# Seven of the 64 products of u and B from VectorE and ScalarE/TensorE to GpSimd

## Chip, cores and metric

One core of a Trainium2 chip. The metric is the device time of one execution in microseconds (us), the median of several runs. TensorE multiplies matrices into PSUM, VectorE, ScalarE and GpSimd work on elements, and SyncE issues most of the transfers (DMA) between DRAM and SBUF. GpSimd works in SBUF only.

## What is computed

A block of three parts on x of shape (8, 64, 16, 16): a gated convolution, a state space mixer that runs over the 256 positions of an image in both directions, and a mixture of 16 experts. The change lies in the mixer. For each direction (f and b, with 128 inner channels and 16 states) it computes

```python
dt = jax.nn.softplus(dbc[..., :DT_RANK] @ dt_proj_w.T + dt_proj_b)
Bm = dbc[..., DT_RANK:DT_RANK + D_STATE]
Cm = dbc[..., DT_RANK + D_STATE:]
A = -jnp.exp(A_log)
dA = jnp.exp(dt[..., None] * A)
dBu = dt[..., None] * Bm[:, :, None, :] * xs[..., None]
_, hs = jax.lax.associative_scan(combine, (dA, dBu), axis=1)   # h = dA * h + dBu
y = jnp.einsum('blds,bls->bld', hs, Cm) + xs * Dvec
```

Below, u is dt * xs. The product of the title is u times one row of B, spread over the 128 channels.

## The kernel before, in words

The kernel has three stages. The first (to about 93 us) is the convolution block, the normalisation and the projections. The second, the state stage (93 to 295 us), is the one that changes. The third is the experts.

The state stage consists of 64 units, numbered m. A unit is one state of one direction and one half of the tokens: 128 channels by 1024 tokens. Four phases of 16 units (`ph = m // 16`) go through the two halves of the forward direction, then of the backward one. Each unit passes through the engines in the same order:

- ScalarE computes the decay, exp(dt * A), into one of four places in SBUF (`state`, L588, exponential L604). It may start when scan m-4 is done. Where a place is used for the first time in a direction its start column is cleared first (L603).
- The product of u and B is made in one of two ways, which the string `KINDS` (L42) picks for each unit. For a unit of kind "D" TensorE spreads the B row over the channels into PSUM (L874), and VectorE multiplies it by u in place (L1252). For a unit of kind "A" ScalarE scales a transposed copy of u by columns of B (`scale_u`, L616, eight instructions at L622), and TensorE transposes the result into PSUM (L870, eight transposes). Both kinds take turns in two places of PSUM (`PA`), each free again when the scan that read it is done. There are 26 D and 38 A units. A third kind, "P", is in the code, but no unit has it.
- VectorE runs the scan (`scan`, L1243, instruction L1259): decay from SBUF, product from PSUM, result into one of three buffers. Scan m waits for GpSimd's product m-3.
- GpSimd multiplies the scan's result by the C row (`product`, L426, instruction L432). The C row comes by a DMA of 512 KB from DRAM (L363), which SyncE issues when product m-4 is done.
- TensorE adds that product to the sum over states in PSUM (`add_state`, L884, L888).

The order on each engine is written out by hand. TensorE's order is: spread of m (`spread`, L862), then the sum of m-3. After unit 9 of a phase it transposes the u of the next phase (`turn_u`, L804) into `third`, the first half of the PSUM tensor `PB`; ScalarE copies it out in unit 11. At a phase's start TensorE opens a new sum with D * xs (L943) when VectorE has gated the old one (L1268, after the third scan of the phase). ScalarE's order is: the scalings for m+1, if that is an A unit, then the decay of m. VectorE puts the dt addition (L1204) after the third scan and the forming of u (L1210) after the sixth scan of phases 0 to 2, both for the phase to come, with both inputs in SBUF. In phase 3 the output projection (units 52 to 55), normalisation and routing of the first token half are worked in between the scans (L1363 to L1376, with ScalarE's square at unit 57 and root at unit 59).

For a P unit the code before already has: a transfer of the B row to SBUF (L371), issued behind the C row of unit c-2, where c is the P unit; GpSimd's product of u and that row in SBUF (`shared_dbu`, L434, instruction L443), ahead of its state product of c-2; and the decay in PSUM in place of SBUF (L591). Units below `LAST_THIRD` = 50 have the decay in `third`, later ones in one of the two places of `PA`.

Of the kernel before, what the change touches and what calls it, by code (L numbers as in the profile page):

```python
# [35 lines left out]
OUT_AT = (52, 53, 54, 55)  # L36
BANK = 512
SPLIT = 3
UNITS = 4 * NS
PART_AT = (2, 5)  # L40
TURN_U, COPY_U = 9, 11
KINDS = ("DDADAADADAADADAA"  # L42
         "DADAADADAADADAAD"
         "ADADAADADAADADAA"
         "DAADADAADAADAAAD")
SHARED = tuple(m for m, kind in enumerate(KINDS) if kind == "P")
SCALED = tuple(m for m, kind in enumerate(KINDS) if kind == "A")
LAST_THIRD = 50
# [23 lines left out]
def hybrid_block(nc, x, consts, wpack, rows, kband, kband3, dtw, w12, w3, bcd, drows, out):  # L72
    with ExitStack() as ctx:
# [3 lines left out]
        def sem(name):  # L77
            return ctx.enter_context(nc.semaphore(name))
# [155 lines left out]
        s_b, s_dA, s_dbu, s_h, s_prod, s_sum, s_y = [sem(n) for n in (  # L234
            "b_spread", "decay", "dbu", "scanned", "hc_product", "state_sum", "y_gated")]
# [18 lines left out]
        def place(b, t):  # L254

            return (BH * (t // 4) + b) * BANK + (t % 4) * P
# [14 lines left out]
        def zeroed(m):  # L271

            return KINDS[m] == "P" or not any(KINDS[c] != "P" and c % 4 == m % 4 for c in range(m // 32 * 32, m))

        places = []
        for c, kind in enumerate(KINDS):
            places.append(2 if kind == "P" and c < LAST_THIRD else sum(at < 2 for at in places) % 2)
# [5 lines left out]
        def slot_of(m):  # L283

            return third if place_of(m) == 2 else PA[:, place_of(m) * HALF:(place_of(m) + 1) * HALF]

        def same_place(m):

            earlier = [c for c in range(m) if place_of(c) == place_of(m)]
            return earlier[-1] if earlier else None  # L290

        def thirds(end):

            return [m for m in SHARED if m < min(end, LAST_THIRD)]

        def products(m):

            return sum(KINDS[c] == "D" for c in range(m))

# [162 lines left out]
        def _(act):  # L462
# [125 lines left out]
            def state(ph, s, m):  # L588
                d, hf = ph // 2, ph % 2
                decay = dA[:, m % 4, :]  # L590
                if KINDS[m] == "P":  # L591
                    decay = slot_of(m)
# [108 lines left out]
        def _(pe):  # L701
# [160 lines left out]
            def spread(ph, s, m):  # L862
                d, c0 = ph // 2, (ph % 2) * HALF
                slot = slot_of(m)
                if KINDS[m] != "P" and same_place(m) is not None:
                    pe.wait_ge(s_h, same_place(m) + 1)
                if KINDS[m] == "A":
                    for t in range(TILES):
                        pe.wait_ge(s_scl, TILES * SCALED.index(m) + t + 1)
                        last = nc.tensor.transpose(slot[:, t * P:(t + 1) * P], scl[SCALED.index(m) % 2][:, t * P:(t + 1) * P], ident)  # L870
                    last.then_inc(s_b, 1)
                elif KINDS[m] == "D":
                    for q in range(2):
                        last = nc.tensor.matmul(slot[:, q * BANK:(q + 1) * BANK], sel[:, s, :],  # L874
                                                bc[:, d, c0 + q * BANK:c0 + (q + 1) * BANK], start=True, stop=True)
                    last.then_inc(s_b, 1)
                if m in OUT_AT:
                    out_proj_tile(OUT_AT.index(m))
                elif m == 61:
                    turn_xf(0)  # L880
                elif m == 62:
                    logits(0)
# [9 lines left out]
            def out_proj_tile(t):  # L892

                for b in range(BH):
                    g = (t % 4) * BH + b
                    for d in range(2):
                        if d == 1:
                            pe.wait_ge(s_y, 5 + t // 4 * 2 + (b if t >= 4 else 1))
                        last = nc.tensor.matmul(side[:, g * CH:(g + 1) * CH], zs[:, d, place(b, t):place(b, t) + P], outT[:, d, :],
                                                start=(d == 0), stop=(d == 1), skip_group_check=True)  # L900
                last.then_inc(s_o, 1)
# [7 lines left out]
            def turn_xf(h):  # L909
                pe.wait_ge(s_xf, h + 1)  # L910
                for t in range(4 * h, 4 * h + 4):
                    last = nc.tensor.transpose(side[:, (t % 4) * P:(t % 4 + 1) * P], tmpA[:, t * P:(t + 1) * P], ident)
                last.then_inc(s_xfT, 1)

            def logits(h):
                pe.wait_ge(s_xfsb, h + 1)
                for t in range(4 * h, 4 * h + 4):
                    last = nc.tensor.matmul(side[:, (t % 4) * BH * NE:(t % 4 + 1) * BH * NE], xfT[:, t * P:(t + 1) * P], gw,
                                            start=True, stop=True)
                last.then_inc(s_lgt, 1)  # L920
# [8 lines left out]
            for ph in range(4):  # L929
                d, c0 = ph // 2, (ph % 2) * HALF  # L930
                pe.wait_ge(s_bcs[d][ph % 2], 16 * 2 * SPLIT)
                for s in range(NS):
                    m = NS * ph + s
                    spread(ph, s, m)
                    if s < LAG and ph:
                        add_state(m - LAG, s == LAG - 1)
                    if s == (LAG if ph else 0):
                        if m == 0:
                            pe.wait_ge(s_z, 2)
                        for q in range(2):  # L940
                            if ph:
                                pe.wait_ge(s_y, 2 * ph - 1 + q)
                            nc.tensor.matmul(PB[:, HALF + q * BANK:HALF + (q + 1) * BANK], Ddiag[:, d, :],  # L943
                                             xs[:, d, c0 + q * BANK:c0 + (q + 1) * BANK], start=True, stop=False,
                                             skip_group_check=True)
                    if s >= LAG:
                        add_state(m - LAG, False)
                    if s == TURN_U and ph < 3:
                        turn_u(ph + 1)
# [550 lines left out]
```

## Time and profile before

| | us |
|---|---|
| median of 3 runs | 405.19 (404.98 to 407.33) |
| the profiled execution | 406.42 |
| its span, first to last instruction | 403.3 |
| VectorE busy | 313.7 (78% of the span) |
| TensorE busy (matmuls) | 345.8 (86%) |
| ScalarE busy | 248.7 (62%) |
| GpSimd busy | 203.5 (50%) |

The chain of work that ended last passes through TensorE for 46% of the span, VectorE 19%, ScalarE 15% and GpSimd 5%. The mean granted clock of TensorE is 0.96 of full speed. Busy times are sums over stages with different limits, so the state stage has to be read by itself. In the rows PE is TensorE, PEld its weight loads, DVE VectorE, ACT ScalarE, POOL GpSimd and SPq the queue of SyncE; L1259 is line 1259 of the kernel.

### The profile page before, as it was taken

What the parts mean: (1) busy time and instruction counts of PE and PEld (TensorE: products, weight loads), DVE (VectorE), ACT (ScalarE), POOL (GpSimd) and SP (SyncE); (2) the same over time, 40 slices, a digit from 0 to 9 for tenths busy, and PEclk for the clock granted to TensorE, in tenths of its full rate; (3) what the DMA queues carried; (4) which work ended last, traced back from release to release, by engine and by line L of the source; (5) the groups of instructions that cost most, each with busy time, mean ns of one, the idle gap of its engine ahead of it and who ended that gap; (6) DMA issues with size and microseconds to landing.
All of it is one profiled execution on the core that took longest, in us unless ns stands there. A gap on an engine that the chain in (4) does not pass through costs nothing.

```text
span 403.3 us, 4788 instructions
## 1 busy us (share of the span) xinstructions
PE 345.8 (86%) x1602; PEld 169.4 (42%) x1602; DVE 313.7 (78%) x334; ACT 248.7 (62%) x484; POOL 203.5 (50%) x113
## 2 busy tenths in 40 slices
PE   1589699655989969899799998996999999999993
PEld 0557643222544525454255454644435323332330
DVE  2967524647999998999999998897984867856563
ACT  1335143989969995699686998479342453343331
POOL 2400000104879975889678897765623333344443
PEclk9999699968899989999899999998999999999999
DMA  9400001245446553465834654444036222052221
GB/s 171 137 1 2 2 0 33 68 131 160 150 166 201 195 181 129 154 208 182 276 129 162 205 208 164 165 136 126 35 128 166 77 80 71 18 179 96 89 78 26
DMA packets 26311, 49.27 MB, mean 122 GB/s; under 512 B 9312, under 2 KB 13408, under 8 KB 26288
## 3 DMA queue, kind: packets, MB, share of 16 engines
q1 hardware_dynamic: 23520, 47.59, 36.4%
q10 hardware_dynamic: 2768, 1.39, 1.8%
q8 instruction: 12, 0.20, 0.2%
q14 instruction: 11, 0.09, 0.1%
HBM read 47.00 MB, written 1.18 MB: 119 GB/s over the span
## 4 chain that ended last, share of the span: by engine, by line
PE 46%; DVE 19%; ACT 15%; issue 12%; POOL 5%; DMA 1%; POOLq 0%; SPq 0%; DVEq 0%; ACTq 0%
PE PA L955 14%; PE PB L979 7%; ACT scl L622 6%; PE PB L888 6%; DVE arena L1259 4%; DVE hst L1259 4%; ACT arena L604 4%; PE PA L870 3%; POOL arena L432 3%; PE PB L943 2%; POOL prod L432 2%; DVE PA L1252 2%; PE PA L800 2%; PE PB L800 2%; PE PB L785 2%
## 5 line engine op out<-in xcount | busy, mean ns | idle before, releaser
L1259 DVE TENSOR_TENSOR_SCAN arena<-arena,PA 128x1024 f32<-128x1024 f32 x43 | 97.3, 2277 | 6.6 <-ACT arena L604 3.4
L888 PE MATMUL PB<-arena,cst 128*128 128x512 f32 x168 | 82.2, 613 | 0.0
L458 POOL TENSOR_TENSOR xsb<-xsb,arena 128x512 f32<-128x512 f32 x32 | 40.7, 1271 | 61.8 <-DVE arena L1391 61.6
L604 ACT ACTIVATE arena<-dt,Aneg 128x1020 f32<-128x1020 f32 x64 | 71.1, 1145 | 0.0
L432 POOL TENSOR_TENSOR arena<-arena 128x1024 f32<-128x1024 f32 x22 | 53.8, 2450 | 32.0 <-DVE arena L1259 31.1
L677 ACT ACTIVATE dt<-PA 128x1024 f32<-128x1024 f32 x32 | 32.8, 1026 | 57.1 <-PE PA L955 57.1
L1384 DVE TENSOR_TENSOR dt<-dt,PA 128x1024 f32<-128x1024 f32 x32 | 39.1, 1221 | 28.1 <-ACT dt L677 27.4
L622 ACT ACTIVATE scl<-xin,row 128x128 f32<-128x128 f32 x152 | 46.7, 398 | 9.5 <-PE PA L870 9.5
L1259 DVE TENSOR_TENSOR_SCAN hst<-arena,PA 128x1024 f32<-128x1024 f32 x21 | 47.8, 2275 | 3.3 <-issue 1.8
L622 ACT ACTIVATE scl<-tmpA,row 128x128 f32<-128x128 f32 x152 | 46.6, 397 | 5.3 <-PE PA L870 5.3
L870 PE MATMUL PA<-cst,scl 128*128 128x128 f32 x304 | 41.5, 281 | 9.2 <-DVE arena L1259 5.5
L955 PE MATMUL PA<-xin,u 64*128 64x512 f32 x192 | 48.4, 618 | 0.6 <-DVE dt L1384 0.4
L870 PEld LDWEIGHTS PA<-cst,scl 128*128 128x128 f32 x304 | 35.3, 144 | 32.4 <-DVE arena L1259 14.2
L888 PEld LDWEIGHTS PB<-arena,cst 128*128 128x128 f32 x168 | 31.2, 198 | 25.8 <-issue 23.3
L888 PE MATMUL PB<-prod,cst 128*128 128x512 f32 x84 | 39.6, 594 | 0.0
L1252 DVE TENSOR_TENSOR PA<-u,PA 128x1024 f32<-128x1024 f32 x26 | 31.5, 1212 | 2.9 <-PE PA L874 2.9
L432 POOL TENSOR_TENSOR arena<-arena,xsb 128x1024 f32<-128x1024 f32 x11 | 26.0, 2360 | 12.7 <-DVE arena L1259 7.8
L421 POOL CAST xsb<-tmpB 128x512 bf16<-128x512 f32 x1 | 0.6, 612 | 55.6 <-DVE tmpB L1182 55.6
L955 PEld LDWEIGHTS PA<-xin,u 64*128 64x128 f32 x192 | 16.2, 185 | 29.7 <-ACT dt L677 15.6
L432 POOL TENSOR_TENSOR prod<-hst,arena 128x1024 f32<-128x1024 f32 x10 | 24.7, 2469 | 6.2 <-DVE hst L1259 6.2
L979 PE MATMUL PB<-dt,u 128*64 128x512 f32 x96 | 25.9, 618 | 0.5 <-DVE dt L1384 0.5
L432 POOL TENSOR_TENSOR arena<-arena,v 128x1024 f32<-128x1024 f32 x10 | 23.7, 2366 | 3.2 <-DVE arena L1259 2.9
(228 smaller groups left out, 426.6 us busy)
## 6 DMA issues: line engine op xcount, KB each, us to landing
arena<-bc_rows SPq DMA_DIRECT2D x32, 512.0 KB, 4.1
v<-bc_rows SPq DMA_DIRECT2D x16, 512.0 KB, 4.3
xsb<-bc_rows SPq DMA_DIRECT2D x16, 512.0 KB, 4.3
arena<-dispatch_rows SPq DMA_DIRECT2D x64, 128.0 KB, 3.0
u<-in_w SPq DMA_DIRECT2D x3, 512.0 KB, 4.6
arena<-in_kband ACTq DMA_DIRECT2D x2, 272.0 KB, 7.1
xsb<-in_x SPq DMA_DIRECT2D x2, 256.0 KB, 4.6
row<-in_rows SPq DMA_DIRECT2D x1, 512.0 KB, 5.4
```

The costliest lines, as they stand in the source:

```text
L432: nc.gpsimd.tensor_tensor(prod[k], hst[k], csb[m % CRING], ALU.mult).then_inc(s_prod, 1)
L458: nc.gpsimd.tensor_tensor(half_cols(acc, n // NE), half_cols(acc, n // NE), gb[:, n % 2, :], ALU.add).then_inc(s_acc, 1)
L604: nc.scalar.activation(decay_cols(decay, d), decay_cols(dt[:, d, hf * HALF:(hf + 1) * HALF], d), ACT.Exp, scale=Aneg[:, d, s]).then_inc(s_ ...
L622: nc.scalar.activation(scl[j % 2][:, t * P:(t + 1) * P], uT[ph % 2][:, t * P:(t + 1) * P], ACT.Copy, scale=bT[:, d, t % 4, at:at + 1]).the ...
L677: nc.scalar.activation(sil[:, n % 2, :], PA[:, 0:HALF], ACT.Silu).then_inc(s_sil, 1)
L870: last = nc.tensor.transpose(slot[:, t * P:(t + 1) * P], scl[SCALED.index(m) % 2][:, t * P:(t + 1) * P], ident)
L888: last = nc.tensor.matmul(PB[:, HALF + q * BANK:HALF + (q + 1) * BANK], ident, prod[k][:, q * BANK:(q + 1) * BANK], start=False, stop=stop ...
L955: last = nc.tensor.matmul(dst[:, b * BANK:(b + 1) * BANK], w[p0], xfT[p0, q * BANK:(q + 1) * BANK], start=True, stop=True)
L979: last = nc.tensor.matmul(PB[b * CH:(b + 1) * CH, HALF + k * BANK:HALF + (k + 1) * BANK], weights(n)[1], hid[:, k, b * BANK:(b + 1) * BANK ...
L1252: tt(slot, u[:, d, c0:c0 + HALF], slot, ALU.mult).then_inc(s_dbu, 1)
L1259: nc.vector.tensor_tensor_scan(scan_order(hst[m % HRING], d), scan_order(decay, d), scan_order(slot, d), 0.0, ALU.mult, ALU.add).then_inc( ...
L1384: tt(hid[:, n % 2, :], sil[:, n % 2, :], PA[:, HALF:2 * HALF], ALU.mult).then_inc(s_hid, 1)
```

## The change

`KINDS` gets seven P units: 6, 13, 21, 29, 37, 45 and 62. There are then 21 D and 36 A units. By phase the D units go from 7, 7, 6, 6 to 5, 5, 5, 6, the A units from 9, 9, 10, 10 to 9 each. Some units change places between D and A, units 18 and 19 and units 58 and 59 among them. The first six P units have their decays in `third`, unit 62 in `PA`. As the output projection writes into the second half of `third`, TensorE gets a wait ahead of it for the scan of the last unit that used that place (45).

```diff
-KINDS = ("DDADAADADAADADAA"
-         "DADAADADAADADAAD"
-         "ADADAADADAADADAA"
-         "DAADADAADAADAAAD")
+KINDS = ("DDADAAPADAADAPAA"
+         "DAADAPADAADAAPAD"
+         "DAADAPADAADAAPAD"
+         "DAADADAADADAAAPD")
 SHARED = tuple(m for m, kind in enumerate(KINDS) if kind == "P")
 SCALED = tuple(m for m, kind in enumerate(KINDS) if kind == "A")
 LAST_THIRD = 50
@@ spread @@
                 if m in OUT_AT:
+                    if m == OUT_AT[0]:
+                        pe.wait_ge(s_h, thirds(UNITS)[-1] + 1)
                     out_proj_tile(OUT_AT.index(m))
```

## Rows read from the trace of the kernel before

**Rows 1.** Busy time of each engine (and instructions) in the state stage.

```profile
core 0: us, PE busy (x) PEld busy (x) DVE busy (x) ACT busy (x) POOL busy (x), PEclk, DMA share, GB/s
93.00:295.00 202.00, 178.81 (x690) 95.70 (x690) 193.16 (x129) 165.37 (x385) 151.77 (x64) 0.96 0.48 164
```

**Rows 2.** VectorE's waits, state stage: us in total, times, longest.

```profile
DVE arena L1259 <- ACT arena L604: 3.4, 2, 2.7
DVE arena L1259 <- PE PA L870: 2.0, 3, 1.2
```

**Rows 3.** Groups by line: shapes, count | busy us, mean ns | idle before.

```profile
L1259 DVE TENSOR_TENSOR_SCAN arena<-arena,PA 128x1024 f32<-128x1024 f32 x43 | 97.3, 2277 | 6.6 <-ACT arena L604 3.4 <-PE PA L870 2.0 <-issue 0.6
...
L1252 DVE TENSOR_TENSOR PA<-u,PA 128x1024 f32<-128x1024 f32 x26 | 31.5, 1212 | 2.9 <-PE PA L874 2.9
```

**Rows 4.** VectorE's timeline, phase 0: start, duration (us), line, tile, count, [idle before].

```profile
103.52 4.46 DVE L1259 TENSOR_TENSOR_SCAN arena<-arena,PA 128x1024 f32<-128x1024 f32 x2
107.90 2.26 DVE L1259 TENSOR_TENSOR_SCAN hst<-arena,PA 128x1024 f32<-128x1024 f32 x1
110.07 1.56 DVE L1210 TENSOR_TENSOR u<-dt,xs 128x1024 f32<-128x1024 f32 x1
111.56 1.22 DVE L1252 TENSOR_TENSOR PA<-u,PA 128x1024 f32<-128x1024 f32 x1
112.81 4.46 DVE L1259 TENSOR_TENSOR_SCAN arena<-arena,PA 128x1024 f32<-128x1024 f32 x2
```

**Rows 5.** GpSimd's timeline at the same time.

```profile
105.88 2.36 POOL L432 TENSOR_TENSOR arena<-arena,xsb 128x1024 f32<-128x1024 f32 x1 [1.32 <-DVE arena L1259]
108.20 2.35 POOL L432 TENSOR_TENSOR arena<-arena 128x1024 f32<-128x1024 f32 x1
110.51 3.35 POOL L432 TENSOR_TENSOR prod<-hst,arena 128x1024 f32<-128x1024 f32 x1
```

**Rows 6.** TensorE's timeline at the same time, matmuls only.

```profile
108.97 0.60 PE L874 MATMUL PA<-bc,sel 96*128 96x512 bf16 x2
109.40 1.88 PE L888 MATMUL PB<-arena,cst 128*128 128x512 f32 x4
111.12 1.04 PE L870 MATMUL PA<-cst,scl 128*128 128x128 f32 x8
111.99 1.45 PE L888 MATMUL PB<-arena,cst 128*128 128x512 f32 x3
```

**Rows 7.** VectorE's timeline where phase 0 is gated; the last scan is unit 20.

```profile
147.48 1.26 DVE L1268 TENSOR_TENSOR zs<-PB,zs 128x512 f32<-128x512 f32 x2
148.66 2.43 DVE L1204 TENSOR_TENSOR dt<-dt,u 128x1024 f32<-128x1024 f32 x1
151.01 2.27 DVE L1259 TENSOR_TENSOR_SCAN arena<-arena,PA 128x1024 f32<-128x1024 f32 x1
154.51 2.29 DVE L1259 TENSOR_TENSOR_SCAN hst<-arena,PA 128x1024 f32<-128x1024 f32 x1 [1.23 <-PE PA L870]
```

**Rows 8.** GpSimd's timeline at the same time.

```profile
147.65 2.36 POOL L432 TENSOR_TENSOR arena<-arena,v 128x1024 f32<-128x1024 f32 x1 [0.95 <-DVE arena L1259]
```

**Rows 9.** VectorE's timeline in the tail: scans 56, 57, 59, 60 and 61.

```profile
264.63 2.29 DVE L1259 TENSOR_TENSOR_SCAN hst<-arena,PA 128x1024 f32<-128x1024 f32 x1
267.59 2.29 DVE L1259 TENSOR_TENSOR_SCAN arena<-arena,PA 128x1024 f32<-128x1024 f32 x1 [0.67 <-ACT arena L604]
...
275.77 2.29 DVE L1259 TENSOR_TENSOR_SCAN hst<-arena,PA 128x1024 f32<-128x1024 f32 x1 [1.76 <-issue]
...
279.62 2.28 DVE L1259 TENSOR_TENSOR_SCAN arena<-arena,PA 128x1024 f32<-128x1024 f32 x1
282.53 2.29 DVE L1259 TENSOR_TENSOR_SCAN arena<-arena,PA 128x1024 f32<-128x1024 f32 x1 [0.64 <-issue]
```

**Rows 10.** ScalarE's timeline in the tail: the scalings for units 58 and 62.

```profile
264.02 2.44 ACT L622 ACTIVATE scl<-xin,row 128x128 f32<-128x128 f32 x8
...
278.96 2.45 ACT L622 ACTIVATE scl<-xin,row 128x128 f32<-128x128 f32 x8
```

**Rows 11.** Transfers by line: count, KB each, median us from issue to landing.

```profile
v<-bc_rows SPq DMA_DIRECT2D x16, 512.0 KB, 4.3
```

## The prediction

> **What bounds the kernel now.** I read the busy time by stage first. The 64 units of the state stage take 202 us, half of the span, and in them VectorE is busy 193.16 us, TensorE 178.81, ScalarE 165.37 and GpSimd 151.77 [rows 1]. So VectorE is the bound, TensorE stands close behind it, and ScalarE and GpSimd have 37 and 50 us to spare. The list of waits then says who holds VectorE up in the 9 us that are left: mostly a decay of ScalarE (3.4 us in two waits, 2.7 in the longer) and a transposed product of TensorE (2.0 in three) [rows 2]. The groups by line give VectorE's work: scans of 2.28 us and, for a D unit, a product of 1.21 us [rows 3]. Last I read each engine's timeline in dense stretches for the pace, which is a little shorter than a duration because neighbours overlap. From the start of scan 3 at 103.52 two scans reach 107.90, 2.19 each; a product takes 1.25 to the scan behind it [rows 4]. GpSimd starts a product 2.36 after its scan started and takes 2.32 each [rows 4, 5]. TensorE takes 0.43 for the spread of a D unit, 1.72 for one unit's sum of states and 0.87 for the eight transposes of an A unit [rows 6].
>
> By these paces an A unit costs VectorE 2.19 and TensorE 2.59; a D unit 3.44 and 2.15; a P unit, which this change brings in, VectorE 2.19, TensorE 1.72 and GpSimd 4.64. The two engines balance in the mix, and a P unit relieves both at GpSimd's cost.
>
> **The change, part by part.** *Products of VectorE.* D units fall from 26 to 21, so five products go: 5 x 1.25 = 6.25 us off the engine that bounds, all of them in units 0 to 47.
>
> *Two units fewer on ScalarE and TensorE.* Each is eight scalings (2.44 us [rows 10]) and eight transposes (0.87). Except in the tail (below) neither ends a wait of VectorE, so I count nothing for them. The cover is the idle time of [rows 1]; without it GpSimd's lateness, next, would be felt more.
>
> *Seven products on GpSimd.* Each is one 128x1024 product of operands in SBUF, as the state product is: 2.32 us. It stands in GpSimd's queue ahead of the state product of unit c-2. Behind it wait the scan of c (for this product), the state product of c-2 and with it the scan of c+1 (three buffers), and TensorE's sum for c-2, which stands ahead of the spread of c+2. With zero at the start of scan c-3, and c-2 and c-1 both A units (29 and 45): the state product of c-3 runs from 2.36 to 4.68, the new one to 7.00, that of c-2 to 9.32. Scan c could start at 3 x 2.19 = 6.57 and waits until about 7.1 (0.1 for the hand-over, an estimate): 0.53. Scan c+1 could start at 9.29 and waits to 9.42: 0.13. The sum for c-2 then runs to about 11.2, the D spread of c+2 is ready at 11.83 and VectorE was free at 11.61: 0.22. Together 0.9, so 1.8 for the two. At 21 and 37 unit c-2 is a D: scan c cannot start before 4 x 2.19 - 2.19 + 1.25 = 7.82, so nothing. At 6 the forming of u (at 110.07) falls onto the same GpSimd instructions and holds the next one by 1.0 us: 3.35 instead of 2.35 [rows 4, 5]. With that I get 0.2 at scan 7, 0.2 at product 8 and 0.6 at scan 10, behind the transposes of u: 1.0. At 13 TensorE comes out of this late, and scan 15 waits 0.65. Unit 62 lies among routing work of VectorE. Waits in all: 1.0 + 0.65 + 1.8 = 3.45 us given back.
>
> *A wait taken away.* D moves from unit 18 to 19, behind the gating of phase 0. Today scan 20, an A unit, waits 1.23 us for TensorE there [rows 7]; the product of 19 now fills that time. 1.23 us gained.
>
> *Collisions of VectorE with GpSimd.* The dt addition at 148.66 has both inputs in SBUF, met a GpSimd product that ran from 147.65, and took 2.43 us [rows 7, 8], where GpSimd's own instruction kept its 2.36. The Trainium skill (SBUF — State Buffer, section "Who interferes with whom") says that a VectorE instruction with two SBUF inputs contends with a GpSimd instruction that reads SBUF, and that whoever issues first blocks the other. The rows agree in both orders (2.43 here, 3.35 above). A fuller GpSimd queue makes it the first comer more often. In phase 1 I find its instruction just begun when the addition comes, so that the pace there goes from 2.35 to 2.32 + about 1.0: 0.9 lost. For the three other such instructions of phases 1 and 2 I take 0.25 each, an estimate near the lower end of 0 to 1.0 (1.0 is what the one behind took after its wait): the forming of u that met GpSimd at 110.07 had a pace of 1.49 [rows 4], 0.24 over the product beside it. Together 1.65.
>
> *The scan of a P unit.* No row shows a scan with its decay in PSUM and its product in SBUF. From below the bound is today's pace, 2.19, as no reason is seen for less: one operand stays in SBUF and one in PSUM. From above it is 2.19 + 2.32, if the scan waits for GpSimd's instruction as the addition does. I take 2.19: the gating of y, also with one operand in each, ran at 147.48 in 0.63 us a half beside GpSimd's 2.36 us product, neither of them lengthened [rows 7, 8].
>
> *Decays in PSUM.* Seven more column clears and seven exponentials that write PSUM; no row of ScalarE writes there. From 0 up to the 5 us per P unit that its 37 idle us allow, this is hidden; I take nothing, since it runs some units ahead of the scan. TensorE's new wait ahead of the output projection at unit 52 is for scan 45, done seven units earlier: nothing. It would hold everything behind it on TensorE if GpSimd were that late.
>
> *B rows.* Each is 512 KB issued behind the C row of c-2, when the state product of c-6 ends, and needed three units later, at least 3 x 2.19 = 6.6 us. Such rows land in 4.3 us [rows 11]. Nothing taken; if two at once took twice that, some 2 us would show at each P unit.
>
> *The tail.* Units 58 and 59 change kinds, and 62 is P instead of A. Today the scaling for 58 at 264.02 stands ahead of the decay of 57, and scan 57 starts 2.96 us behind scan 56 instead of 2.19: 0.77 [rows 9, 10]. With 58 a D unit this goes. The wait ahead of scan 59 (1.76) ends on a chain through variance and root that starts with scan 57, so it moves along. The scaling for 62 at 278.96 stands ahead of the decay of 61, and scan 61 starts 2.91 behind scan 60: 0.72. With 62 P this goes too. 1.49 gained, carried through to the experts, whose first product waits for the last scans.
>
> *Sum.* 6.25 + 1.23 - 3.45 - 1.65 + 1.49 = 3.87 us. The profiled execution took 406.42 us with a span of 403.3, so it should become 402.5 and 399.4. Against the median of 405.19, which is 1.2 below the profiled execution, I forecast 401.3 us.
>
> **The rivals.** *The waits do not appear.* GpSimd's 50 idle us [rows 1] and the buffers between the engines take up the lateness: then only the gains count, 6.25 + 1.23 + 1.49 = 8.97, and the time is 396.2. For it speaks that the waits are all under 1 us; against it the sum above for a P unit behind two A units. About half-way, 398, is as likely as the end.
>
> *GpSimd becomes the bound.* Each new product costs VectorE as much in waits as it saves. Then what is left is the tail, 405.19 - 1.49 = 403.7. For it: a P unit takes GpSimd 4.64 us against VectorE's 2.19. Against it: over the stage 71 x 2.32 = 165 us fit into 202. The Trainium skill (GPSIMD Engine Reference, section "Performance versus the Vector engine") calls VectorE the rule for elementwise work and GpSimd about half as fast; 2.32 beside 1.25 agrees, and by that rule alone the move would lose.
>
> *Slower.* The P scans wait for GpSimd's port. The place is each of the seven scans: it comes on average in the middle of a GpSimd instruction, 1.16 us, and then holds GpSimd for 2.19, of which I let half come back through the next state product. 7 x (1.16 + 1.1) = 16 on top of the forecast: 417. It decides against the change from 3.87 / 7 = 0.55 us per P scan. Against it speak the gating rows; for it only that no such scan has run.
>
> **How the numbers follow.** Forecast 0.58 (its own range 399.5 to 403.0), no waits 0.19, GpSimd the bound 0.14, port 0.09. One per cent, 4.05 us or 401.1, is about what a measurement here tells from no change; the forecast lies on that line, so half of its chance, 0.29, counts as faster. Faster: 0.29 + 0.19 = 0.48. Within 1%: 0.29 and 0.12 of the bound case, 0.41. Slower: 0.09 and the 0.02 left, 0.11. The range reaches from 397.5, which cuts off the lower half of the no-wait case, to 404.5, which leaves out the port.
>
> **What would show it.** VectorE's products at line 1252 should number 21; scans should keep 2.28 us, in P units too; the wait of the scan for line 443 should come to about 1 us in two places; the wait of scan 20 for the transposes should be gone, and so should those of 57 and 61. The dt additions should show up to 3.3 us. I am wrong if P scans are longer than 2.3 us, if GpSimd's products run without a gap through whole phases, or if TensorE's waits on the state product grow past 1 us per P unit.

## The result and the profile after

| us | before | after |
|---|---|---|
| median of 22 executions each | 406.06 (404.72 to 408.44) | 404.37 (400.67 to 406.14) |
| ratio of after to before | | 0.9944, 95% from 0.9922 to 0.9966 |
| the profiled execution | 406.42 | 404.14 |
| its span | 403.3 | 402.2 |
| start of the first scan | 93.06 | 96.08 |
| first scan to start of the last scan, "the stage" below | 199.52 | 195.46 |
| from there to the end of the span | 110.67 | 110.66 |

The change gains 1.7 us by the medians and 2.3 by the ratio (0.0056 of 406.06); 3.9 was forecast. The profiled pair holds two things that cancel in part: the stage is 4.06 us shorter, nearly the forecast sum, but the first scan starts 3.02 later, in a part of the kernel that the change doesn't touch.

The groups by line of the changed kernel, VectorE and then GpSimd, in the columns of [rows 3] (lines behind the diff are two higher):

```profile
L1261 DVE TENSOR_TENSOR_SCAN arena<-arena,PA 128x1024 f32<-128x1024 f32 x38 | 85.8, 2274 | 6.3 <-ACT arena L604 3.5 <-PE PA L870 2.3
L1254 DVE TENSOR_TENSOR PA<-u,PA 128x1024 f32<-128x1024 f32 x21 | 25.5, 1215 | 4.3 <-PE PA L874 4.1
L1261 DVE TENSOR_TENSOR_SCAN arena<-PB,xnT 128x1024 f32<-128x1024 f32 x5 | 11.4, 2276 | 0.2
...
L443 POOL TENSOR_TENSOR xnT<-u,xnT 128x1024 f32<-128x1024 f32 x7 | 18.5, 2639 | 0.2 <-DMA xnT<-bc_rows 0.2
```

VectorE has 21 products left, 6.0 us less than in [rows 3]. A scan with its decay in PSUM (`PB,xnT`) takes 2276 ns, as every other. GpSimd's seven products cost it 18.5 us: five took 2.35 to 2.37 us each, and the two that run beside a dt addition 3.34 and 3.35.

TensorE's waits in the state stage (us in total, times, longest), of after:

```profile
PE PB L890 <- POOL arena L432: 5.5, 4, 2.6
PE PB L945 <- DVE zs L1270: 5.1, 3, 1.7
```

The same view of before:

```profile
PE PB L943 <- DVE zs L1268: 6.8, 3, 2.9
```

Before has no wait of TensorE for GpSimd at all; this one is new, and its longest is 2.6 us. The longest wait for the gating has shrunk from 2.9 to 1.7. Both will matter.

VectorE's timeline of after in the columns of [rows 4], around the P units 6 and 13, at the gating of phase 0, and at units 26 to 28:

```profile
113.07 1.57 DVE L1212 TENSOR_TENSOR u<-dt,xs 128x1024 f32<-128x1024 f32 x1
114.57 2.27 DVE L1261 TENSOR_TENSOR_SCAN arena<-PB,xnT 128x1024 f32<-128x1024 f32 x1
116.98 2.29 DVE L1261 TENSOR_TENSOR_SCAN arena<-arena,PA 128x1024 f32<-128x1024 f32 x1
119.36 1.23 DVE L1254 TENSOR_TENSOR PA<-u,PA 128x1024 f32<-128x1024 f32 x1
...
125.60 2.29 DVE L1261 TENSOR_TENSOR_SCAN arena<-arena,PA 128x1024 f32<-128x1024 f32 x1 [0.50 <-PE PA L870]
...
133.78 2.29 DVE L1261 TENSOR_TENSOR_SCAN arena<-PB,xnT 128x1024 f32<-128x1024 f32 x1
137.09 2.29 DVE L1261 TENSOR_TENSOR_SCAN hst<-arena,PA 128x1024 f32<-128x1024 f32 x1 [1.01 <-ACT arena L604]
...
150.45 2.71 DVE L1206 TENSOR_TENSOR dt<-dt,u 128x1024 f32<-128x1024 f32 x1
153.08 1.22 DVE L1254 TENSOR_TENSOR PA<-u,PA 128x1024 f32<-128x1024 f32 x1
154.33 2.29 DVE L1261 TENSOR_TENSOR_SCAN arena<-arena,PA 128x1024 f32<-128x1024 f32 x1
...
172.38 1.21 DVE L1254 TENSOR_TENSOR PA<-u,PA 128x1024 f32<-128x1024 f32 x1
173.62 2.29 DVE L1261 TENSOR_TENSOR_SCAN hst<-arena,PA 128x1024 f32<-128x1024 f32 x1
176.37 4.46 DVE L1261 TENSOR_TENSOR_SCAN arena<-arena,PA 128x1024 f32<-128x1024 f32 x2 [0.46 <-ACT arena L604]
```

Read the starts against the paces of 2.19 for a scan and 1.25 for a product; what a start comes later than its pace is called lost. Behind P unit 6, scan 7 starts 2.41 after scan 6 (0.22 lost), product 8 another 2.38 later (0.19), and scan 10 waits. Behind P unit 13, scan 14 comes 3.31 later (1.12 lost), and it waits for ScalarE, not for GpSimd. At 153.08 the product of unit 19 follows the dt addition at once: the wait of scan 20 [rows 7] is gone. At 176.37 scan 27 starts 2.75 after scan 26 (0.56 lost), again for ScalarE. Unit 43 of phase 2 repeats that.

ScalarE's timeline of after just ahead of that scan:

```profile
171.89 1.01 ACT L612 COPY tmpA<-PB 128x1024 f32<-128x1024 f32 x1 [2.50 <-PE PB L810]
172.80 2.45 ACT L622 ACTIVATE scl<-xin,row 128x128 f32<-128x128 f32 x8
175.15 2.18 ACT L604 ACTIVATE arena<-dt,Aneg 128x1020 f32<-128x1020 f32 x2
```

ScalarE sat 2.5 us idle for TensorE's transposes of the next phase's u, and then had scalings to do ahead of the decay that scan 27 wants.

### The profile page after: what moved, and what is told of

Same layout as the page of the kernel before. It is cut to its first block, busy times and chain, and to the rows that moved or that the text cites. A ratio compares the mean times of both kernels' runs of the same rounds, so it can differ in the third digit from the quotient of the medians.

```text
span 402.2 us, 4755 instructions
## 1 busy us (share of the span) xinstructions
PE 339.1 (84%) x1576; PEld 164.8 (41%) x1576; DVE 309.1 (77%) x329; ACT 244.6 (61%) x475; POOL 221.1 (55%) x120
## 4 chain that ended last, share of the span: by engine, by line
PE 41%; DVE 21%; POOL 14%; ACT 12%; issue 9%; DMA 1%; POOLq 0%; SPq 0%; DVEq 0%; ACTq 0%
PE PA L957 14%; POOL arena L432 9%; DVE arena L1261 9%; PE PB L981 7%; ACT scl L622 4%; PE PB L890 4%; POOL prod L432 4%; DVE hst L1261 3%; ACT arena L604 2%; PE PA L765 2%; DVE PA L1254 2%; PE PA L800 2%; PE PB L800 2%; PE PB L901 2%; PE PA L870 1%
## 5 line engine op out<-in xcount | busy, mean ns | idle before, releaser
L1261 DVE TENSOR_TENSOR_SCAN arena<-arena,PA 128x1024 f32<-128x1024 f32 x38 | 85.8, 2274 | 6.3 <-ACT arena L604 3.5
L604 ACT ACTIVATE arena<-dt,Aneg 128x1020 f32<-128x1020 f32 x57 | 63.1, 1136 | 0.0
L622 ACT ACTIVATE scl<-xin,row 128x128 f32<-128x128 f32 x144 | 43.9, 390 | 8.9 <-PE PA L870 8.9
L622 ACT ACTIVATE scl<-tmpA,row 128x128 f32<-128x128 f32 x144 | 43.9, 391 | 5.5 <-PE PA L870 5.5
L870 PE MATMUL PA<-cst,scl 128*128 128x128 f32 x288 | 38.7, 278 | 9.8 <-DVE arena L1261 6.4
L870 PEld LDWEIGHTS PA<-cst,scl 128*128 128x128 f32 x288 | 33.3, 142 | 31.7 <-DVE arena L1261 13.1
L1261 DVE TENSOR_TENSOR_SCAN hst<-arena,PA 128x1024 f32<-128x1024 f32 x19 | 43.2, 2276 | 3.1 <-ACT arena L604 2.7
L890 PEld LDWEIGHTS PB<-arena,cst 128*128 128x128 f32 x168 | 30.0, 193 | 33.7 <-issue 24.3
L1254 DVE TENSOR_TENSOR PA<-u,PA 128x1024 f32<-128x1024 f32 x21 | 25.5, 1215 | 4.3 <-PE PA L874 4.1
L432 POOL TENSOR_TENSOR prod<-hst,arena 128x1024 f32<-128x1024 f32 x10 | 23.6, 2364 | 4.8 <-DVE hst L1261 4.8
```

The costliest lines, as they stand in the source:

```text
L432: nc.gpsimd.tensor_tensor(prod[k], hst[k], csb[m % CRING], ALU.mult).then_inc(s_prod, 1)
L604: nc.scalar.activation(decay_cols(decay, d), decay_cols(dt[:, d, hf * HALF:(hf + 1) * HALF], d), ACT.Exp, scale=Aneg[:, d, s]).then_inc(s_ ...
L622: nc.scalar.activation(scl[j % 2][:, t * P:(t + 1) * P], uT[ph % 2][:, t * P:(t + 1) * P], ACT.Copy, scale=bT[:, d, t % 4, at:at + 1]).the ...
L890: last = nc.tensor.matmul(PB[:, HALF + q * BANK:HALF + (q + 1) * BANK], ident, prod[k][:, q * BANK:(q + 1) * BANK], start=False, stop=stop ...
L1254: tt(slot, u[:, d, c0:c0 + HALF], slot, ALU.mult).then_inc(s_dbu, 1)
L1261: nc.vector.tensor_tensor_scan(scan_order(hst[m % HRING], d), scan_order(decay, d), scan_order(slot, d), 0.0, ALU.mult, ALU.add).then_inc( ...
```

## The experiments

**Does the changed kernel start its scans later by itself?** Both kernels were run again unchanged: e1 is the kernel before, e2 the changed one. (Texts of expectations name the runs e1 to e12; each is introduced by its name.)

> The kernel before, unchanged, to see its span and granted clock run by run. In the profiled pair the state stage (first scan to last scan) went from 199.5 us to 195.5, but the first scan came 3.0 us later (96.1 against 93.1). Theory 1 (the time ahead of the stage depends on the clock that TensorE is granted there, and varies from execution to execution): the first scan of this run lies anywhere from 93 to 96.5 us, the state stage at 199.5 within 0.5, and spans rise as the mean granted clock falls. Theory 2 (the changed kernel starts its stage later by itself): first scan at 93.1 within 0.5 again. Theory 3 (the state stage itself varies by microseconds, and one profile misled): its length differs from 199.5 by over 1 us.

> The changed kernel, unchanged. Theory 1: state stage 195.5 us within 0.5; first scan between 93 and 96.5, by the clock in the stretch from 20 to 50 us. Theory 2: first scan at 96.1 within 0.5 whatever the clock does. Theory 3: the state stage differs from 195.5 by over 1 us.

Measured: before 407.2 (403.52 to 408.35), first scan at 95.11, stage 199.50. After 404.74 (402.36 to 405.79), 2.5 below that, but only 0.9978 (0.9940 to 1.0015) of all the executions of before taken with it; first scan at 92.44, stage 197.65. So the first scan has started at 93.06 and 95.11 in before, at 96.08 and 92.44 in after: the later start isn't the change's, and theory 2 falls. The stage of before came out as theory 1 has it; that of after, 2.2 us longer than in its first profile, is the sign of theory 3. The clock goes with the first scan. Busy time by stretch (columns as in [rows 1]; the number behind POOL is the granted clock), first of before, then of after, in the first pair of profiles:

```profile
20.00:30.00 10.00, 8.29 (x148) 5.13 (x148) 6.22 (x24) 3.98 (x11) 0.00 (x0) 1.00 0.00 1
30.00:40.00 10.00, 9.92 (x62) 7.59 (x62) 7.58 (x17) 5.35 (x9) 0.00 (x0) 1.00 0.01 2
```

```profile
20.00:30.00 10.00, 6.89 (x129) 3.78 (x117) 6.32 (x22) 3.97 (x11) 0.00 (x0) 0.68 0.01 2
30.00:40.00 10.00, 9.43 (x55) 9.46 (x56) 4.82 (x14) 3.71 (x6) 0.00 (x0) 0.64 0.01 2
```

In the second pair it was the other way round: 0.56 and 0.76 in before, 1.00 and 1.00 in after. Either kernel meets either clock there.

The stage of after was 195.46 once and 197.65 once. TensorE's timeline at unit 6 of the two executions shows one cause; first that of 195.46:

```profile
113.22 1.04 PE L870 MATMUL PA<-cst,scl 128*128 128x128 f32 x8
116.91 1.98 PE L890 MATMUL PB<-arena,cst 128*128 128x512 f32 x4 [2.65 <-POOL arena L432]
118.73 0.60 PE L874 MATMUL PA<-bc,sel 96*128 96x512 bf16 x2
```

and that of 197.65:

```profile
109.97 1.04 PE L870 MATMUL PA<-cst,scl 128*128 128x128 f32 x8
113.28 3.22 PE L890 MATMUL PB<-arena,cst 128*128 128x512 f32 x4 [2.27 <-POOL arena L432]
116.29 1.06 PE L874 MATMUL PA<-bc,sel 96*128 96x512 bf16 x2
```

Behind the new wait for GpSimd the sum takes 3.22 us instead of 1.98 and the spread 1.06 instead of 0.60: the granted clock in these 5 us is 0.69 on average (1.00 in the other execution), so TensorE ran part of them at 1.2 GHz, and product 8, next on VectorE, waited 1.75 for the spread. That makes 1.5 of the 2.2 us up to the gating of phase 0. The other 0.7 lie in the tail, behind the third gating (47.95 us there against 47.25), where the granted clock was 0.66 from 277 to 282 us.

**The pair with the first part's clock held.** To take the first part's clock out of the comparison, TensorE got matmuls that nobody reads in the idle time of the first 90 us, in both kernels alike (e3 and e5 are the kernel before with them, e4 and e6 the changed one):

```diff
+            def fill(count):
+                for _ in range(count):
+                    nc.tensor.matmul(PA[:, 3 * BANK:3 * BANK + P], ident, cst[:, 0:P], start=True, stop=True)
@@ behind the turned input, y3, rows_conv(1) and g3, once each @@
+            fill(4)
@@ behind rows_conv(0) @@
+            fill(1)
@@ behind the transposes of x1 @@
-            stay_warm(PB[:, BANK:2 * BANK], 4)
+            stay_warm(PB[:, BANK:2 * BANK], 8)
@@ behind the transposes of B @@
+            stay_warm(PB[:, 3 * BANK:4 * BANK], 5)
```

> The kernel before, with matmuls whose results nobody reads put where TensorE waits ahead of the state stage: 4 or 1 of 128 columns in five gaps between 17 and 31 us, 4 more of 512 columns in the gap at 40 us, and 5 of 512 columns in the gap at 78 us. Nothing else changes. Theory 1: granted clock 1.0 from 20 us on up to the stage, first scan at 90 to 92.5 us and the same within 0.5 in this kernel and the changed one with the same matmuls; state stage 199.5. Time about 402 to 404. Theories 2 and 3: no sure difference from the kernel before but the microsecond or two that the clock gives.

> The changed kernel with the same unread matmuls. Theory 1: first scan as in the kernel before with these matmuls, within 0.5 us, state stage 195.5, and a time 3.5 to 4.5 us below that kernel's, about 398 to 400. Theory 2: first scan 3 us later than in the kernel before with these matmuls, and so a difference of about 1 us only. Theory 3: a difference of 1 to 2 us, with the loss inside the stage.

> The kernel before with the unread matmuls ahead of the stage, as in e3, with more executions, to be compared with e6. Theory 1 (the change gains about 4 us in the stage; what hid it is the clock that TensorE is granted, ahead of the stage and in one wait inside it): state stage 199.5 us in the profile, median 3 to 4.5 us above e6. Theory 3 (the gain of 4 us in the profiled pair is not what most executions have): 2.5 us or less above e6.

> The changed kernel with the same unread matmuls, as in e4. State stage 195.5 us where the granted clock stays at 1.0 behind TensorE's wait for GpSimd at the first P unit (unit 6), about 197 where it falls to 0.5 there, as in e2. Theory 1: most executions are of the first kind, median near 397. Theory 3: many are of the second kind, median 397.5 to 398.5.

Measured, filled: before 399.51 and again 399.83 (0.9864 and 0.9817 of the kernel before), after 396.98 and again 397.78 (0.9795 and 0.9754). First scans now start between 87.97 and 88.47 in all four, so what is left between them is the stage. Before less after is 2.5 in the first pair and 2.05 in the second. Theory 1 had 3.5 to 4.5 in the first pair and 3 to 4.5 in the second, theory 3 had 1 to 2 and 2.5 or less: so theory 3 is nearer. The first scans also came earlier than the 90 to 92.5 us expected, and the times lower. The profiled stages were 199.79 and 199.36 for before, 195.45 and 196.83 for after. In the first of after the clock held behind unit 6's wait (the sum took 1.98 behind 2.65 of waiting); in the second it fell. TensorE's timeline of that second one, and the clock of the stretch:

```profile
105.13 1.04 PE L881 MATMUL PA<-cst,scl 128*128 128x128 f32 x8
108.81 3.52 PE L901 MATMUL PB<-arena,cst 128*128 128x512 f32 x4 [2.65 <-POOL arena L432]
```

```profile
108.00:112.00 4.00, 3.19 (x4) 1.33 (x5) 3.04 (x2) 4.00 (x11) 4.00 (x3) 0.57 0.35 131
```

Of the second run's six executions, two have a span of 394.4 at a mean clock of 0.987 and 0.988, and four have 395.7 to 396.3 at 0.979 to 0.983. The kernel before splits as well: three at 396.8 to 397.8 and clock 0.980, three at 398.2 to 400.3 and 0.971 to 0.973.

**What the fall at unit 6 costs (e7).** Two unread matmuls stand in that wait, in the PSUM place of unit 8, which is free when scan 5 is done:

```diff
+                    if m == 7:
+                        pe.wait_ge(s_h, same_place(8) + 1)
+                        stay_warm(slot_of(8)[:, 0:BANK], 2)
```

> As e6, with two more unread matmuls of 512 columns in TensorE's wait for GpSimd's product at unit 6 (2.3 to 2.7 us in the profiles so far; the two take 1.7). If the clock falls in that wait in a share of the executions, the slowest executions of e6 vanish: median 0 to 1.5 us below e6, granted clock 1.0 through the first phase in the profile. If the wait does not matter: the same as e6 within 0.3 us.

Measured: 396.33 (396.06 to 397.16), stage 195.44. TensorE's timeline there:

```profile
106.03 1.88 PE L705 MATMUL PA<-cst 128*128 128x512 f32 x4
108.84 1.98 PE L901 MATMUL PB<-arena,cst 128*128 128x512 f32 x4 [0.94 <-POOL arena L432]
```

The sum starts when it did in e6 (108.81), since GpSimd is no earlier; but it runs at 2.4 GHz. The median is 1.45 below that without the filling, and the spans lie between 394.1 and 395.2, so the slower group of four is gone. So it is the clock, and not the lateness alone, that costs these 1.45 us of the median.

**Was the wait of scan 20 a matter of order, or of the clock (e9)?** In the kernel before TensorE waits at each phase's gating ahead of D * xs. The filled kernel before got two unread matmuls in that wait:

```diff
+                        if ph:
+                            stay_warm(third[:, 0:BANK], 2)
```

> The kernel before with the unread matmuls of e3 and e5, and two more of 512 columns (1.7 us) where TensorE waits for VectorE's gating at the start of phases 1 to 3 (2.9, 2.2 and 1.7 us in the profile of before). If the wait of scan 20, 1.23 us, which the forecast counted as one that the change takes away, is there only because the granted clock falls to 0.5 in that wait of TensorE, it vanishes here without any P unit: D * xs at 2.0 us instead of 3.2, stage about 198.0 instead of 199.4, median about 1 to 1.5 us below e5 (399.8). If the wait comes from the order of the work, as the forecast had it, the stage stays at 199.4 within 0.4.

Measured: 399.05 (398.49 to 399.27), stage 197.92, which is 1.44 and 1.87 below the two filled runs of before without it. The median is 0.8 below that of e5, less than expected, and the two come from two chips, on which the kernel before took 405.58 (e9's) and 407.06 (e5's); so the stage and its rows decide here. TensorE's timeline at the gating of phase 0, first of the kernel before, where [rows 7] show the wait:

```profile
148.20 3.20 PE L943 MATMUL PB<-xs,Ddiag 128*128 128x512 f32 x4 [2.94 <-DVE zs L1268]
151.20 2.40 PE L888 MATMUL PB<-arena,cst 128*128 128x512 f32 x4
153.44 1.04 PE L870 MATMUL PA<-cst,scl 128*128 128x128 f32 x8
```

then of this one, with VectorE's timeline behind it:

```profile
143.15 1.98 PE L956 MATMUL PB<-xs,Ddiag 128*128 128x512 f32 x4 [1.22 <-DVE zs L1281]
144.97 1.88 PE L899 MATMUL PB<-arena,cst 128*128 128x512 f32 x4
146.68 1.04 PE L881 MATMUL PA<-cst,scl 128*128 128x128 f32 x8
```

```profile
143.60 2.43 DVE L1217 TENSOR_TENSOR dt<-dt,u 128x1024 f32<-128x1024 f32 x1
145.96 2.27 DVE L1272 TENSOR_TENSOR_SCAN arena<-arena,PA 128x1024 f32<-128x1024 f32 x1
148.15 2.25 DVE L1272 TENSOR_TENSOR_SCAN hst<-arena,PA 128x1024 f32<-128x1024 f32 x1
```

In [rows 7] scan 20 starts 3.50 after scan 19; here 2.19, with the kinds of units unchanged. The four matmuls of D * xs took 3.20 us at the lower clock, and the transposes for scan 20 stood behind them. With the clock held, the order before has no wait there to take away. But in executions as they come it mostly has one: scan 20 starts 3.50 or 3.51 behind scan 19 in all four profiles of before without this filling (the first, e1, e3 and e5).

**The tail alone (e10).** Only the last row of `KINDS` in the filled kernel before (units 58, 59 and 62):

```diff
-         "DAADADAADAADAAAD")
+         "DAADADAADADAAAPD")
```

> The kernel before with the unread matmuls of e5, and of the change the fourth row of kinds alone (58 and 59 swapped, 62 a P unit). The forecast has 1.49 us for it; the profiled pair shows 1.74 from the third gating to the last scan. So the stage should be 197.6 to 197.9, with gatings as in e5 (54.4, 102.9 and 150.5 us behind the first scan), and the median 1.5 us below e5. If the tail's gain needs the rest of the change, the stage stays at 199.4.

Measured: 398.71 (398.46 to 398.92), 1.1 below the second filled run of before (on another chip), stage 197.69. In its profile the stretch from the third gating to the last scan is 47.25 us, as in the first profile of after, against 48.74 to 49.28 in the five profiles of before and its filled forms: 1.5 to 2.0 us from the tail alone. Scans 57 and 61 start 2.20 behind the scans ahead of them, as the forecast had it. What the clock did is another matter here: it held at the first gating of this execution and fell at the second, as D * xs shows on TensorE's timeline:

```profile
143.46 1.98 PE L956 MATMUL PB<-xs,Ddiag 128*128 128x512 f32 x4 [2.93 <-DVE zs L1281]
...
190.58 3.78 PE L956 MATMUL PB<-xs,Ddiag 128*128 128x512 f32 x4 [2.15 <-DVE zs L1281]
```

Scan 20 starts 2.20 behind scan 19 in this profile. The kinds of units up to there are those of before, and nothing fills the wait: where the clock happens to hold, the wait of scan 20 is absent without any help.

**Can the waits behind the P units be had back?** First the P units moved to where ScalarE or GpSimd should have more slack (e8: 6 to 8, 29 to 28, 45 to 44), then the transposes of u moved ahead (e11), then the transposes with the moves of 29 and 45 alone (e12). All are in the filled changed kernel, the last two with the filling at unit 6. First the edit of e8, then that of e11:

```diff
-KINDS = ("DDADAAPADAADAPAA"
-         "DAADAPADAADAAPAD"
-         "DAADAPADAADAAPAD"
+KINDS = ("DDADAADAPAADAPAA"
+         "DAADAPADAADAPAAD"
+         "DAADAPADAADAPAAD"
```

```diff
-TURN_U, COPY_U = 9, 11
+TURN_U, COPY_U = 7, 11
```

> As e6, with the P units put behind a D unit: 6 goes to 8 (units 6 and 8 swap kinds), 29 and 45 go to 28 and 44 (they swap with their neighbours). Numbers of D, A and P units by phase stay. By the working of the forecast a P unit behind two A units costs VectorE 0.9 us, and 1.0 at unit 6, where the forming of u falls on GpSimd's queue; behind a D it costs nothing. So the stage should be 2 to 2.8 us shorter than in e6, about 193 us, and no wait of TensorE for GpSimd over 1 us should be left in phases 0 to 2. If the waits come from GpSimd's load as a whole and not from the place of the P units, the stage stays at 195.5 within 0.5.

> As e7 (the changed kernel with unread matmuls ahead of the stage and in the wait at unit 6), with the transposes of the next phase's u after unit 7 instead of 9. In the profiles of the changed kernel ScalarE waits 2.5 to 4.0 us for these transposes and then comes late with the decays of units 14, 27 and 43 (VectorE waits 1.0, 0.5 and 0.5 us). If that is the cause, these three waits go; at 29 and 45 the waits for GpSimd that the forecast worked out (0.53, 0.13, 0.22) come instead, at 14 only the 0.65 of the forecast: stage 194.5 to 195.2 against 195.44 in e7. If ScalarE's lateness has another cause, its waits stay.

> As e11, and the P units of phases 1 and 2 that stand behind two A units go behind a D and an A (29 to 28, 45 to 44), as in e8. In e8 that alone gave 0.27 us a phase, as scans 29 and 45 then waited 0.67 for ScalarE's decays. With both causes gone phases 1 and 2 should lose their 0.9 each: stage 193.0 to 193.8, and a median 1.5 to 2.4 us below e7 (396.3). If GpSimd's load sets the pace in any order, the stage is as in e8 (194.7) or longer.

Measured: P units moved, 395.61 (395.25 to 396.48), stage 194.66, only 0.8 less than the 195.44 that the changed kernel has where its clock holds (2 to 2.8 were expected); TensorE still waited 1.78 and 1.12 us for GpSimd in phase 0. Transposes ahead, 396.37 (395.79 to 398.22), stage 195.15, within what was expected, but the median is that of e7 (396.33). Transposes ahead with 29 and 45 moved, 395.21 (394.62 to 397.04), stage 194.05, where 193.0 to 193.8 was expected. The waits moved rather than went. VectorE's timeline with the P units moved:

```profile
169.90 2.26 DVE L1272 TENSOR_TENSOR_SCAN arena<-PB,xnT 128x1024 f32<-128x1024 f32 x1
172.76 2.29 DVE L1272 TENSOR_TENSOR_SCAN hst<-arena,PA 128x1024 f32<-128x1024 f32 x1 [0.60 <-ACT arena L604]
```

and with the transposes ahead, P units as in the change:

```profile
167.38 4.44 DVE L1275 TENSOR_TENSOR_SCAN arena<-arena,PA 128x1024 f32<-128x1024 f32 x2
172.27 2.29 DVE L1275 TENSOR_TENSOR_SCAN hst<-PB,xnT 128x1024 f32<-128x1024 f32 x1 [0.45 <-POOL xnT L443]
174.68 2.29 DVE L1275 TENSOR_TENSOR_SCAN arena<-arena,PA 128x1024 f32<-128x1024 f32 x1
```

With P at 28, scan 29 waits for ScalarE's decay. With ScalarE out of the way, the P scan of unit 29 loses 0.52 on GpSimd's product, the next scan 0.22, and the product behind it 0.19: nearly the 0.53, 0.13 and 0.22 that the forecast worked out for this place. In the changed kernel ScalarE is late first and covers them. The transposes ahead together with the moves of 29 and 45 leave 0.40 and 0.43 us at scans 30 and 46.

## Why the prediction went wrong, step by step

**Products of VectorE (6.25).** Right: 21 are left, and five went.

**The scan of a P unit (2.19).** Right: 2262 to 2291 ns, and the rival by GpSimd's port (417) falls. The Trainium skill (SBUF — State Buffer, section "Who interferes with whom") says that a VectorE instruction with at most one SBUF input doesn't contend with GpSimd, outside modes that use both of its ports. A P scan has its decay in PSUM and only the product in SBUF, and the seven scans agree.

**Waits behind the P units (3.45).** Somewhat larger, and in part for another reason. In the first profile they are 0.99 behind unit 6, 0.15 at scan 11, 1.30 around 13, 0.91 around 29 and 0.91 around 45, 4.26 in all, by the starts of scans and products against their paces. At 6 it went as the forecast had it (0.23, 0.19 and 0.57 for its 0.2, 0.2 and 0.6), as long as the clock held. Elsewhere ScalarE is late, behind the transposes of u, where the step "Two units fewer on ScalarE and TensorE" saw no wait of VectorE: with the transposes ahead its waits at 14, 27 and 43 are gone. That step looked at ScalarE's idle time over the stage, not at the 2.5 us which it loses just ahead of a decay. That 29 and 45 still come to the forecast's 0.9 each is luck.

**TensorE's wait for GpSimd at unit 6.** Here the term of 1.0 us was mis-sized, and this is what the sum lacks most. The forecast followed TensorE's lateness there only as a delay of VectorE's schedule. But TensorE stands idle for 2.3 to 2.7 us, and in two of the four profiles without the filling its clock falls to 1.2 GHz behind that. In e2 scan 7, product 8 and scan 10 then lose 0.22, 1.84 and 0.44, 2.50 us in place of 1.0, and the filled wait gave back 1.45 of the median. The sign that the forecast named, waits of TensorE on the state product of over 1 us per P unit, did come: 2.65, 1.13, 1.27 and 1.28 behind four of the seven in the first profile.

**A wait taken away (1.23).** This step failed in its mechanism. Scan 20 starts without a wait in all eight profiles with the change, but the wait did not come from the order of units: it is there in the four profiles of the old order whose clock fell at the gating, and absent in the two (e9 and e10) whose clock held. So the 1.23 us came in where before loses its clock, and are nothing where it doesn't; that the size came out in the profiled pair is luck. What keeps the changed kernel's clock up there isn't shown: TensorE's longest wait for the gating is 1.7 us in place of 2.9, but in e10 the clock held behind 2.93.

**Collisions (1.65).** Right in kind, a little too high. By the starts of neighbours, the dt additions of phases 1 and 2 go from 2.35 and 2.48 to 2.63 and 2.64, the forming of u from 1.12 and 1.20 to 1.50 each: 1.12 in all. The 0.9 taken for one addition was 0.28. The 1.0 us that GpSimd's own product loses beside each dt addition wasn't counted; no scan waits right behind it.

**The tail (1.49).** 1.74 in the profiled pair, and with the clock held on both sides 48.74 - 47.25 = 1.49.

**B rows (0).** They land in 6.2 us at the median, against 3.9 to 4.4 for other rows of that size in the same profile, and GpSimd waited for one of them once, 0.24 us.

**The sum.** By these sizes, and 0.27 for a short wait of scan 37 in before that after hasn't, the profiled pair gives 6.25 + 1.23 + 0.27 - 4.26 - 1.12 + 1.74 = 4.11 us, and its stage shows 4.06. So the 4.06 near the forecast's 3.87 is luck too: that pair is a before with the clock fallen at the gating against an after with the clock held at unit 6. With the clock held on both sides the stage gains 197.92 - 195.44 = 2.48 (one profile of each) and the medians 399.05 - 396.33 = 2.72 (two chips); the forecast's terms without the 1.23 come to 2.64, in which too little for the waits (0.8) and too much for the collisions (0.5) cancel in part. As executions come, the filled kernels differ by 399.83 - 397.78 = 2.05: what the clock costs after at unit 6 (1.45, one chip) outweighs what it costs before at the gating (0.78, two chips). The unfilled kernels showed 1.7 to 2.5 by their medians.

The rival "GpSimd becomes the bound" (403.7) came nearest in time, but not by its mechanism: the products brought more than their waits took. With the clock held on both sides 0.99 of the 2.48 us are gained ahead of the third gating (149.18 less 148.19 behind the first scan), where the tail has no part. What stays open: how often each kernel's clock falls over many executions, and whether some order of TensorE spares both scan 14, which waited 1.01 us with the P units moved too, and product 8, which came 1.06 late when the transposes went ahead.

## What to carry to other kernels

Before a wait is counted as one that a new order takes away, look at the granted clock and at the duration of the same matmuls elsewhere: 3.20 us for four matmuls that take 1.98 in another execution is a clock that fell, and the wait behind it may be absent in the next execution. An engine that takes over work must be judged by the longest wait that it opens on TensorE, not only by its idle time. And where a few us in 400 are at stake, hold the first part's clock alike in both kernels first. Filling TensorE's idle time with matmuls that nobody reads brought 1.4% to 1.8% by itself, more than the change. With the change and the moved P units the time is 0.9711 of the kernel before (0.9683 to 0.9739); with the transposes ahead and 29 and 45 moved, on another chip, 0.9757 (0.9713 to 0.9801).

## What was not expected of the hardware

The length of TensorE's wait didn't decide whether its clock fell. At the same unit of the same kernel it held behind 2.65 us of idle time (the sum took 1.98) and fell behind 2.27 (3.22), and with 2.65 in two filled executions it held once and fell once (1.98 and 3.52). At the gating of phase 0 it fell behind 2.94 in before (D * xs took 3.20) and held behind 2.93 in e10 (1.98). The Trainium skill (TensorE: Matmul & The Clock Gate, section "What's actually happening") says that the clock is released by activity and that the same kernel differs in this from run to run; these rows agree. In the first part of the kernel the clock went with first scans that lie up to 3.6 us apart in the unfilled profiles (92.44 to 96.08).
